# Macaron layer, one core: the last mixture layer's tiles come from two token lists, and the last batch's norm, gate and list are made inside its first five tiles

## The chip, the cores and the metric

One core of one Trainium2 chip runs the whole kernel. The metric is the device time of one execution in microseconds (us), median of the runs. Every time in the trace is in us from the span's start.

## The reference

T = 4 batches x 256 tokens, each a row of H = 512 float32 values. Three residual layers follow each other:

```python
def ffn(x):                                  # x is already normalised
    logits = x @ W_gate + b_gate             # 8 experts
    _, top_idx = top_k(logits, 2)
    y_all = relu(einsum('bsd,edh->bseh', x, W_e) + b_e)
    return take_along_axis(y_all, top_idx[..., None], axis=2).mean(axis=2)

x = x + 0.5 * ffn(layernorm(x))
x = x + attention(layernorm(x))              # one head of width 128
x = x + 0.5 * ffn(layernorm(x))
```

## The kernel before, in words

The kernel is written by hand for five engines: each has its own program (`@block.sync`, `gpsimd`, `scalar`, `tensor`, `vector`), and semaphores order them. The order in which a program is written is the order in which its engine works, so a wait holds up all that stands behind it on that engine. Tokens are kept in 8 blocks of 128 (two for each batch).

A mixture layer (`experts`) doesn't multiply each token by all experts. First the tokens are routed. For each batch: normalise (`moments`, `deviations` on GpSimd, `normalise`), store the rows to `xn_dram`, transpose (`transpose_xn`), make the logits (`gate`, `transpose_logits`), choose two experts (`choose`), count the rank of each pair (token, expert) in its expert (`count`, `pick_rank`, `split_rank`). When all four batches are counted, `route` gives each expert its whole number of 128-row tiles, marks for each pair its tile and row, and 16 small matmuls (`token_list`, with `row_hots` and `mark`) turn the marks into a list: for each tile row the token (`tok`) and the place of its result (`place`). There are NS = 23 tiles, which is the most that can be needed.

Then `experts` does for each tile: a gather by an indirect DMA that GpSimd issues (`gather`, three buffers `xg`), four transposes (L745), a split into a high and a low part (`xt_hi` by ScalarE L563, `xt_lo` by VectorE L1106), 12 matmuls of 128x512 (L768), the bias (VectorE L1114; for the last NB = 2 tiles of each layer by two more matmuls, L760, in TensorE), relu (ScalarE L573) and a scatter to `z_dram` (GpSimd L456). The transposes of tile t + 1 stand ahead of the product of tile t.

Attention is a pipeline over four batches. While batch b is attended, the layer norm and the gate of batch b - 1 for the last layer are done between its steps; those of the last batch come after the attention, and then the routing (VectorE's `route(1)`, the chain from L937 to L1095), in which TensorE has little to do but `warm_up` matmuls that fill the time (L671). TensorE's clock is granted by the chip, at 2.4 or 1.2 GHz (1.00 or 0.50 in the column PEclk).

The end: each token has two results, one from its lower and one from its upper expert. SyncE waits for as many scatters as tiles can hold lower rows (`wait_scatters(1, 0)`), loads those rows in four DMAs of 512 KB over the expert weights that are no longer used (L383), waits for the scatters of the upper rows, loads these in four more, and VectorE adds both to `x` (L1247, L1252). SyncE stores the 8 blocks of `x` (L386, 256 KB each).

## Time and profile before

| what | us |
|---|---|
| runs: median (lowest, highest) | 284.85 (283.98, 286.76) |
| the profiled execution | 284.29 |
| its span | 282.5 |
| TensorE busy with matmuls | 242.9 (86%) |
| VectorE busy | 167.5 (59%) |
| GpSimd busy | 118.7 (42%) |
| ScalarE busy | 102.7 (36%) |
| mean granted clock | 0.96 |

The profiled execution takes 1.8 us more than its span, before and behind it. A busy TensorE is here often busy with fillers or with tiles that carry no rows, so the shares say little; what counts is which engine another waits for in each stage. In a timeline row the columns are the start, the busy time, engine, line and tile, and in brackets the idle time ahead of it with what ended it.

### The profile page before, as it was taken

The page shows a single profiled execution, that of the slowest core. Times are in us where ns is not written, and L with a number is a line of the kernel's source. Part 1 is how long each engine was busy: PE and PEld are TensorE (multiplying, and loading weights), DVE is VectorE, ACT ScalarE, POOL GpSimd, SP SyncE. Part 2 cuts the span into 40 slices and gives each one's busy share as a digit, 9 for nine tenths or more (in the row PEclk, how much of TensorE's full clock was granted, in tenths as well). Part 3 has the DMA queues.
Part 4 walks back from the last instruction along what each step waited for, and adds up shares of the span by engine and source line. Part 5 has one row for each costly group of instructions (what it writes and reads, how often), then busy time and mean ns, then how long its engine had stood idle before and what let it go on. Part 6 is the DMA issues. An engine that isn't in the chain of part 4 may idle for free. (4 is left out here: it accounts for less than half of the span.)

```text
span 282.5 us, 4850 instructions
## 1 busy us (share of the span) xinstructions
PE 242.9 (86%) x1298; PEld 179.9 (64%) x1299; DVE 167.5 (59%) x410; ACT 102.7 (36%) x183; POOL 118.7 (42%) x135
## 2 busy tenths in 40 slices
PE   6676697989999999989999977548999999999850
PEld 2343265867888887748787944325888888888530
DVE  4589946977434444755788869781543343443690
ACT  1987414544343333213344443201334333334110
POOL 4200463764655664324233500014566566564230
PEclk9999999899999999999999999559999999999996
DMA  7999259983444456323401021105344444447993
GB/s 249 386 392 395 105 155 371 412 324 109 158 148 135 130 153 234 105 78 143 148 3 74 0 78 74 75 0 150 110 162 158 151 131 149 148 145 251 331 329 134
DMA packets 22788, 49.37 MB, mean 175 GB/s; under 512 B 4332, under 2 KB 4972, under 8 KB 22512
## 3 DMA queue, kind: packets, MB, share of 16 engines
q1 hardware_dynamic: 13712, 26.55, 25.9%
q0 software_dynamic: 7360, 20.46, 22.3%
q10 hardware_dynamic: 1696, 2.11, 2.0%
q8 instruction: 10, 0.16, 0.2%
q14 instruction: 10, 0.08, 0.1%
HBM read 34.42 MB, written 18.35 MB: 187 GB/s over the span
## 5 line engine op out<-in xcount | busy, mean ns | idle before, releaser
L456 POOL DMA_INDIRECT z_dram<-yrow,place x46 | 50.0, 1087 | 61.5 <-ACT yrow L573 44.1
L448 POOL DMA_INDIRECT xg<-xn_dram,tok x46 | 47.2, 1026 | 49.5 <-DVE tok L1095 33.2
L1106 DVE TENSOR_TENSOR xt_lo<-tp_ps,xt_hi 128x512 fp32r<-128x512 f32 x46 | 31.8, 691 | 56.9 <-ACT xt_hi L563 55.7
L573 ACT ACTIVATE yrow<-ypre 128x512 f32<-128x512 f32 x42 | 26.6, 632 | 85.4 <-issue 44.5
L563 ACT ACTIVATE xt_hi<-tp_ps 128x512 fp32r<-128x512 f32 x46 | 26.7, 581 | 15.1 <-PE tp_ps L745 15.1
L745 PE MATMUL tp_ps<-ident,xg 128*128 128x128 f32 x184 | 28.1, 276 | 3.8 <-DMA xg<-xn_dram,tok 3.8
L768 PE MATMUL y_ps<-whi,xt_hi 128*128 x96 | 28.9, 422 | 2.3 <-ACT xt_hi L563 2.0
L745 PEld LDWEIGHTS tp_ps<-ident,xg 128*128 128x128 f32 x184 | 22.7, 142 | 11.9 <-DMA xg<-xn_dram,tok 6.4
L768 PE MATMUL qk_ps<-whi,xt_hi 128*128 x88 | 26.7, 425 | 0.8 <-DVE wlo L304 0.3
L768 PE MATMUL y_ps<-whi,xt_lo 128*128 x96 | 27.1, 405 | 0.0
L768 PE MATMUL y_ps<-wlo,xt_hi 128*128 x96 | 26.8, 402 | 0.0
L441 POOL TENSOR_TENSOR rstd<-var_eps,neg_half 128x2 f32<-128x2 f32 x12 | 8.8, 730 | 40.1 <-DVE var_eps L944 40.1
L768 PE MATMUL qk_ps<-whi,xt_lo 128*128 x88 | 24.1, 396 | 0.0
L768 PE MATMUL qk_ps<-wlo,xt_hi 128*128 x88 | 23.9, 393 | 0.0
L1114 DVE TENSOR_TENSOR ypre<-y_ps,be_bc 128x512 f32<-128x512 f32 x22 | 15.2, 691 | 11.9 <-PE y_ps L768 9.8
L768 PEld LDWEIGHTS y_ps<-whi,xt_lo 128*128 128x128 f32 x96 | 18.5, 194 | 4.2
L768 PEld LDWEIGHTS y_ps<-wlo,xt_hi 128*128 128x128 f32 x96 | 18.4, 191 | 4.3
L671 PE MATMUL rk_ps<-ones 128*128 128x512 bf16 x63 | 18.8, 453 | 2.3 <-POOL neg_half L410 2.3
L768 PEld LDWEIGHTS y_ps<-whi,xt_hi 128*128 128x128 f32 x96 | 16.5, 189 | 6.5 <-issue 4.5
L1114 DVE TENSOR_TENSOR ypre<-qk_ps,be_bc 128x512 f32<-128x512 f32 x20 | 13.8, 692 | 10.7 <-PE qk_ps L768 8.6
L304 DVE TENSOR_TENSOR wlo<-raw,whi 128x1024 fp32r<-128x1024 f32 x16 | 19.0, 1216 | 0.5 <-ACT whi L506 0.5
L768 PEld LDWEIGHTS qk_ps<-wlo,xt_hi 128*128 128x128 f32 x88 | 16.6, 189 | 3.9
(130 smaller groups left out, 342.1 us busy)
## 6 DMA issues: line engine op xcount, KB each, us to landing
raw<-in_L_ffn_W_e_dram SPq DMA_DIRECT2D x16, 512.0 KB, 9.1
z_rows<-z_dram SPq DMA_DIRECT2D x6, 512.0 KB, 3.3
x<-in_L_attn_x_dram SPq DMA_DIRECT2D x8, 256.0 KB, 3.7
be_bc<-in_L_ffn_b_e_dram SPq DMA_DIRECT2D x2, 1024.0 KB, 12.2
xn_dram<-xn ACTq DMA_DIRECT2D x8, 256.0 KB, 2.1
whi<-z_dram SPq DMA_DIRECT2D x4, 512.0 KB, 4.6
wlo<-z_dram SPq DMA_DIRECT2D x4, 512.0 KB, 8.1
out_dram<-x SPq DMA_DIRECT2D x8, 256.0 KB, 3.3
```

Of the source, the lines that this page charges most:

```text
L304: eng.tensor_tensor(half(wlo, n), half(raw, n), half(whi, n).bitcast(F32), ALU.subtract).then_inc(done, 1)
L441: pool.tensor_tensor(rstd[:, s:s + TB], var_eps[:, s:s + TB], neg_half[:], ALU.pow).then_inc(rstd_made, 1)
L448: pool.indirect_dma_start(out=xg[:, t % XG, :], out_offset=None, in_=xn_dram[f][:, :], in_offset=bass.IndirectOffsetOnAxis(ap=tok[:, t:t + ...
L456: pool.indirect_dma_start(out=z_dram[f][:, :], out_offset=bass.IndirectOffsetOnAxis(ap=place[:, t:t + 1], axis=0), in_=yrow[:, t % YB, :], ...
L563: act.activation(xt_hi[:, t % 2, :], tp_ps[(n0 + t) % 2][:], ACT.Copy).then_inc(tp_copied, 1)
L573: act.activation(yrow[:, t % YB, :], ypre[:, t % 2, :] if t < NY else y_ps[t % 2][:], ACT.Relu, scale=HALF_MEAN).then_inc(yrow_made, 1)
L671: pe.matmul(bank[:], ones[:], ones[:].unsqueeze(1).broadcast_to([P, 4, P]), start=True, stop=True)
L745: last = pe.transpose(tp_ps[(n0 + t) % 2][:, c * P:(c + 1) * P], xg[:, t % XG, c * P:(c + 1) * P], ident[:])
L768: last = pe.matmul(y_ps[t % 2][:], rows[:, t % 2, c * P:(c + 1) * P], w[:, bass.ds(e * WE + c * H, H)], start=(n == 0), stop=(rows is xt_l ...
L1106: dve.tensor_tensor(xt_lo[:, t % 2, :], tp_ps[(n0 + t) % 2][:], xt_hi[:, t % 2, :].bitcast(F32), ALU.subtract).then_inc(xt_made, 1)
L1114: dve.tensor_tensor(ypre[:, t % 2, :], y_ps[t % 2][:], be_bc[:, bass.ds(e * H, H)], ALU.add).then_inc(ypre_made, 1)
```

## The change

- **Two lists.** NA = 5 tiles can be filled with whole tiles from batches 0 to 2 alone, whatever the routing: 12 columns of 128 pairs less 127 left over for each of 8 experts, rounded up to tiles. When batch 2 is counted, `slots_early` gives experts 0 to 4 upward their full tiles up to five, and a small list of 12 matmuls (into `v_ps`) names their rows. What the first list took is marked, and a second list of 18 tiles takes the rest (`leave_early`, `tile_starts`, `slots`, `tokens(2)`).
- **Inside the first five tiles** of the last layer stand the last batch's norm (ahead of tile 0 on VectorE), its transposes and gate (tile 0 on TensorE), its logits and counts (tile 1), and the second list (tile 3). The three warm-up matmuls behind the first transposes are gone. GpSimd issues two gathers, computes the last batch's deviations, and goes on with gathers 2 and 3; before gather 5 it waits for the second list.
- **The last batch of attention** is written in another order on TensorE and VectorE: batch 2's moments stand ahead of batch 3's score maximum, both waiting rank splits are done in one with twice the columns, and batch 3's attention result is added to its first block before `slots_early` and to its second behind it.
- **The end.** Before it loads the lower rows, SyncE waits until all 23 gathers of the last layer have landed.
- **The first layer.** TensorE adds the bias only for the last tile (NY = 22 for layer 0, 21 for layer 1); VectorE does it for tile 21.
- Buffers of the last layer (`xg_late`, `xt_hi_late`, and so on) lie elsewhere, so that attention can still be running; its result rows use the slots of `xn`. Loops start at tile 5 instead of 2.

```diff
-    NB = 2
-    NY = NS - NB
+    NY = (NS - 1, NS - 2)
+    JA = (NT - TB) * TOP_K
+    NA = -(-(JA * P - E * (P - 1)) // P)
...
+        LISTS = [(0, NS, J, g_ps), (0, NA, JA, v_ps), (NA, NS - NA, J, g_ps)]
...
-        HEADS, STEP = (E, 2), 6
+        HEADS, STEP = (E, NA), 6
...
             for k in range(TOP_K):
+                if k == 0:
+                    for s in range(XG):
+                        sp.wait_ge(gathered[s], 16 * 2 * slot_uses(XG, s))
                 wait_scatters(1, k)
...
+                listed(f, norm_no[("g1", NT - TB)] if f else NT)
                 for t in range(XG + 1):
+                    if f and t == 2:
+                        deviations("g1", B - 1)
                     gather(f, t)
                 for t in range(NS):
+                    if f and t + XG + 1 == NA:
+                        listed(2, len(norms))
                     if t + XG + 1 < NS:
                         gather(f, t + XG + 1)
                     scatter(f, t)
...
+                def inside(t):
...
+                    if f and t == 0:
+                        transpose_xn("g1", B - 1)
+                    if f and t == 1:
+                        transpose_logits(1, B - 1)
+                    if f and t == 3:
+                        token_list(2)
+                    if f and t == NA - 1:
+                        next_transposes(t + 1)
...
+                    if f and t == 0:
+                        next_transposes(1)
+                        gate(1, B - 1)
+                    if f and t == 1:
+                        count(1, B - 1)
+                        next_transposes(2)
...
+            b = B - 1
+            dve.wait_ge(x_att, TB * b)
+            moments("g1", b - 1)
+            score_max(b)
+            normalise("g1", b - 1)
+            choose(1, b - 2)
+            invert_sums(b)
+            split_rank(1, b - 3, 2)
+            row_hots(1, b - 3, 2)
+            choose(1, b - 1)
+            add_attention(b, 0, 1)
+            slots_early()
+            row_hots(1, b - 1)
+            add_attention(b, 1)
+            tokens(1)
             dve.wait_ge(x_att, TB * B)
-            moments("g1", B - 1)
-            normalise("g1", B - 1)
-            choose(1, B - 2)
...
+            moments("g1", b)
+            tile_experts(1)
+            normalise("g1", b)
+            leave_early()
             experts(1)
```

TensorE, from the last rank count to the second product of the last layer, before (`rk_ps` holds the ranks, `g_ps` the logits and the list, `tp_ps` the transposed rows, `y0_ps` and `qk_ps` the two product banks):

```order
L722 MATMUL rk_ps<-onehot,ones 128x8
L733 MATMUL g_ps<-mark,row_hot 128x46 x16
L671 MATMUL rk_ps<-ones 128x512 x10
L745 MATMUL tp_ps1<-ident,xg 128x128 x4
L671 MATMUL rk_ps<-ones 128x512 x3
...
L745 MATMUL tp_ps0<-ident,xg 128x128 x4
L768 MATMUL y0_ps<-whi,xt_lo 128x512 x4
L745 MATMUL tp_ps1<-ident,xg 128x128 x4
```

and now, with the product of tile 0 around the last batch's transposes:

```order
L809 MATMUL v_ps<-mark_a,row_hot 128x10 x12
L745 MATMUL sp_ps<-ones 128x512 x10
L821 MATMUL tp_ps1<-ident,xg_late 128x128 x4
...
L758 MATMUL tp_ps0<-ident,xn 128x128 x4
L758 MATMUL tp_ps1<-ident,xn 128x128 x4
L845 MATMUL y0_ps<-whi,xt_lo_late 128x512 x4
L821 MATMUL tp_ps0<-ident,xg_late 128x128 x4
L771 MATMUL g_ps<-xt_gate,wg 32x256 x4
```

The eight transposes of `xn` and the gate moved from ahead of the list into tile 0, and the transposes of tile 1 now stand behind product 0 instead of inside it.

VectorE at tile 1 of the last layer, now (before, two bias rows and two `xt_lo` rows stood here alone, since the routing was over):

```order
L1277 TENSOR_TENSOR ypre_late<-y_ps,be_bc 128x512
L1082 TENSOR_REDUCE logit<-g_ps 128x16
...
L1130 TENSOR_SCALAR rank_t<-rank_u 128x4
L1269 TENSOR_TENSOR xt_lo_late<-tp_ps,xt_hi_late 128x512
...
L1277 TENSOR_TENSOR ypre_late<-qk_ps,be_bc 128x512
L1256 TENSOR_TENSOR picked<-onehot,excl 128x128
L1258 TENSOR_REDUCE start_t<-picked 128x16
L1259 TENSOR_TENSOR slot_t<-start_t,rank_t 128x16
L1177 TENSOR_TENSOR in_tile<-iota_t,slot_t 128x16x18
```

The choice, the ranks and the tile numbers of the last batch moved in ahead of the low part of tile 2, the marks behind the bias of tile 1.

SyncE ahead of the lower rows' loads, now:

```order
L418 TENSOR_LOAD sent [waits gathered2,sent_made,gathered1,gathered0]
```

Before it, the same row waited for `sent_made` alone; the register loads of the counts and all eight row loads stand behind it.

## Rows read from the trace of the kernel before

**Rows 1.** Chain of work that ended last: start us, us, what.

```profile
189.69 3.30 DMA xg<-xn_dram,tok
...
198.50 2.80 PE qk_ps L768 x12
201.29 0.44 PE tp_ps L745 x4
...
258.53 5.97 DMA z_dram<-yrow,place
```

**Rows 2.** Timeline of VectorE, last batch of attention: start us, us, operation [idle].

```profile
166.08 0.69 DVE L1206 TENSOR_REDUCE smax<-sp_ps 128x2 f32<-128x512 f32 x1 [0.34 <-PE sp_ps L826]
...
166.88 1.28 DVE L937 BATCH_NORM_STATS2 stats<-x 128x6 f32<-128x512 f32 x2
...
168.41 0.17 DVE L944 TENSOR_SCALAR var_eps<-mv 128x2 f32<-128x2 f32 x1
...
170.42 0.22 DVE L971 TENSOR_REDUCE logit<-g_ps 128x16 f32<-128x64 f32 x1
...
171.73 0.18 DVE L1000 TENSOR_TENSOR picked<-onehot,rk_ps 128x32 f32<-128x32 bf16 x1
...
172.57 0.69 DVE L1033 TENSOR_TENSOR row_hot<-iota_r,slot_r 128x512 bf16<-128x512 bf16 x1
```

**Rows 3.** Timeline of VectorE, the routing behind the last batch.

```profile
184.68 0.19 DVE L1000 TENSOR_TENSOR picked<-onehot,rk_ps 128x32 f32<-128x32 bf16 x1
...
187.69 0.68 DVE L1033 TENSOR_TENSOR row_hot<-iota_r,slot_r 128x512 bf16<-128x512 bf16 x1
...
189.23 0.18 DVE L1095 TENSOR_SCALAR tok<-place 128x23 uint32<-128x23 uint32 x1
```

**Rows 4.** Timeline of TensorE, last batch of attention and product 0.

```profile
168.45 0.44 PE L704 MATMUL g_ps<-ident,logit_t 128*128 128x128 f32 x2 [1.84 <-ACT logit_t L537]
...
170.01 1.13 PE L842 MATMUL sp_ps<-pt,v 128*128 128x256 f32 x4 [0.69 <-ACT pt L653]
...
194.57 1.19 PE L768 MATMUL y_ps<-whi,xt_hi 128*128 x4
```

**Rows 5.** Timeline of TensorE, first layer's last two tiles.

```profile
112.25 1.02 PE L760 MATMUL qk_ps<-be_bc,ident 128*128 x2
...
115.91 1.02 PE L760 MATMUL y_ps<-be_bc,ident 128*128 x2
```

**Rows 6.** Timelines of GpSimd and VectorE, from the first layer to attention.

```profile
121.12 0.98 POOL L456 DMA_INDIRECT z_dram<-yrow,place  x1 [2.21 <-ACT yrow L573]
122.11 0.74 POOL L441 TENSOR_TENSOR rstd<-var_eps,neg_half 128x2 f32<-128x2 f32 x1
...
119.03 0.17 DVE L944 TENSOR_SCALAR var_eps<-mv 128x2 f32<-128x2 f32 x1
```

**Rows 7.** Windows of 1 us: busy PE, PEld, DVE, ACT, POOL; PEclk; DMA share; GB/s.

```profile
177.00:178.00 1.00, 0.00 (x0) 0.00 (x0) 0.57 (x2) 0.00 (x0) 0.29 (x1) 0.95 0.00 0
...
191.00:192.00 1.00, 1.00 (x5) 0.36 (x3) 0.00 (x0) 0.00 (x0) 0.95 (x1) 0.72 0.54 90
```

**Rows 8.** The end: timelines of SyncE, GpSimd and TensorE.

```profile
254.88 0.88 SPq L383 DMA_DIRECT2D whi<-z_dram  x2
...
256.62 0.98 POOL L448 DMA_INDIRECT xg<-xn_dram,tok  x1 [0.30 <-PE tp_ps L745]
...
263.70 0.66 PE L745 MATMUL tp_ps<-ident,xg 128*128 128x128 f32 x4 [1.11 <-DMA xg<-xn_dram,tok]
```

**Rows 9.** Windows of the end, columns as in rows 7.

```profile
254.90:259.00 4.10, 4.10 (x22) 3.35 (x21) 2.07 (x3) 1.20 (x3) 2.46 (x3) 1.00 0.74 206
259.00:264.50 5.50, 4.24 (x22) 3.05 (x20) 2.08 (x3) 1.86 (x4) 1.55 (x2) 1.00 1.02 394
264.50:266.00 1.50, 1.44 (x5) 0.88 (x6) 0.98 (x2) 0.49 (x1) 0.99 (x1) 1.00 0.62 130
266.00:278.00 12.00, 6.11 (x25) 4.32 (x23) 9.15 (x12) 1.19 (x2) 2.44 (x2) 0.95 0.94 345
```

More of the change, by code:

```diff
@@ L82, in macaron_kernel @@
         be_bc = sb("be_bc", [P, E * H])
+        with ExitStack() as late:
+            xg_late = sb("xg_late", [P, XG, H], at=late)
+            xt_hi_late = sb("xt_hi_late", [P, 2, H], F32R, at=late)
         wqkv = sb("wqkv", [P, NC, 3 * D])
@@ L112, in macaron_kernel @@
         incl = sb("incl", [P, E])
+        bounds = sb("bounds", [P, 2, E])
+        full = sb("full", [P, E])
+        taken = sb("taken", [P, E])
         rank_f = sb("rank_f", [P, J])
@@ L851, in project_out @@
                 for q in range(TB):
+                    if q and between is not None:
+                        between()
                     pe.matmul(y_ps[q][:], ot[:, q * P:(q + 1) * P], wo[:], start=True, stop=True
@@ L891, in _ @@
                 transpose_prob(b)
[L892 to L893 removed]
+                project_v(b + 1)
                 mix_v(b)
@@ new lines, in tokens @@
+            def tokens(n):
+                first, tiles, _, bank = LISTS[n]
+                part = slice(first, first + tiles)
+                dve.wait_ge(list_done, n + 1)
+                link(dve.tensor_scalar(place_lo[:, part], list_at(tiles, bank)[:, 0, :], float(NO_PAIR), None,
+                                       ALU.add))
+                link(dve.tensor_tensor(place[:, part], list_at(tiles, bank)[:, 1, :], place_lo[:, part], ALU.add))
+                dve.tensor_single_scalar(tok[:, part], place[:, part], T - 1, ALU.bitwise_and
+                                         ).then_inc(tok_made, 1)
@@ L1062, in route, with leave_early, tile_starts @@
+            def leave_early():
+                step(dve.tensor_tensor(taken[:], bounds[:, 1, :], bounds[:, 0, :], ALU.subtract))
+                link(dve.tensor_scalar(out_a[:], out_a[:], -float(OUT), float(OUT), ALU.mult, ALU.add))
+                link(dve.tensor_tensor(rank_t[:, 0:JA], rank_t[:, 0:JA], out_a[:], ALU.add))
+            def tile_starts(f):
                 pick_rank(f, B - 1)
@@ L1071, in route @@
                 dve.wait_ge(dve_step, tile_step)
-                tile_step = step(dve.tensor_tensor_scan(incl[:], ntile[:], zeros_e[:], 0.0, ALU.add, ALU.add))
+                if f:
+                    link(dve.tensor_tensor(full[:], ntile[:], taken[:], ALU.subtract))
+                tile_step = step(dve.tensor_tensor_scan(incl[:], full[:] if f else ntile[:], zeros_e[:], 0.0,
+                                                        ALU.add, ALU.add))
                 dve.wait_ge(dve_step, rank_step)
@@ L1207, in _, with invert_sums, add_attention @@
                 dve.tensor_scalar(nmax[:], smax[:], -SCALE, None, ALU.mult).then_inc(nmax_made, 1)
+            def invert_sums(b):
+                dve.wait_ge(prob_made, TB * (b + 1))
+                link(dve.reciprocal(pinv[:], psumrow[:]))
+            def add_attention(b, first=0, end=TB):
+                for q in range(first, end):
+                    i = TB * b + q
+                    dve.wait_ge(bo_added, i + 1)
+                    dve.wait_ge(wo_done, i + 1)
+                    dve.scalar_tensor_tensor(out=x[:, i, :], in0=y_ps[q][:], scalar=pinv[:, q:q + 1],
+                                             in1=x[:, i, :], op0=ALU.mult, op1=ALU.add).then_inc(x_att, 1)
+            for b in range(B - 1):
+                score_max(b)
                 if b:
```

371 lines of the change are left out of this document (229 added, 142 removed).

## The prediction

> **What bounds the kernel now.** I read the chain of waits first, then the timelines of the stages that the change touches, then windows of the end. The chain [rows 1] runs on TensorE through the last layer: a tile is 12 matmuls of 2.80 us and four transposes of 0.44, a pitch of 3.24, without gaps. Ahead of that it leaves TensorE. The first gather takes 3.30 us (issued 189.69, landed 193.0), and product 0 starts at 194.57 [rows 4]. What it waited for is VectorE's routing: its last step `tok` ends at 189.41 [rows 3]. At the other end the chain leaves TensorE at the scatter of 258.53, the last one whose rows the end waits for; four scatters follow it, of tiles that carry no rows. From 259 on the DMA engines are what is full: 394 GB/s, then 345 until 278 [rows 9]. So three places can give time: how early product 0 starts and how densely the first tiles follow, the hand-over from the first layer to attention, and the bytes at the end.
>
> **Part A: first layer, bias of tile 21.** From the start of tile 21 to that of tile 22 TensorE needs 3.66 us (112.25 to 115.91) [rows 5]; transposes are not in it, so against a plain product of 2.80 [rows 1] the two bias matmuls cost 0.86. Is TensorE on the path there? GpSimd's `rstd` of attention's first blocks starts at 122.11, at the end of scatter 22 (121.12 + 0.98), though `var_eps` was ready at 119.20 [rows 6]. Scatter 22 waits for the relu behind product 22, so 0.86 less there is 0.86 less for attention. VectorE gets the bias in exchange and its moments come about 1.2 us later, at 120.4, still ahead of 121.25, when GpSimd is now free. I take **-0.86** (bounds 0, if something else holds attention, and -0.86).
>
> **Part B: how early product 0 starts.** I follow VectorE on the axis of before.
> - Batch 2's result is added at 165.74, where the idle of 0.34 before `smax` begins. The moments now come first: 166.88 to 168.58 is 1.70 us, so they end at 167.45; `smax` and its scale take 0.80 and some 0.1 more: 168.4, where before it was 167.0 [rows 2]. The softmax of batch 3 is 1.4 later. Before, the prob transposes waited behind a logit transpose that was kept until 168.45 [rows 4]; now that copy stands ahead of the softmax, so only 0.8 of the 1.4 is left on TensorE. Batch 2's transposes now stand ahead of the mix, under ScalarE's copy, for another 0.2: the mix starts at 171.0 instead of 170.01 [rows 4], and the count of batch 1 behind it is ready at 172.2.
> - VectorE has been idle for 1.3 us by then. Both rank splits in one: 0.84 (171.73 to 172.57), row-hots of twice the columns 1.3 (one is 0.69): 174.4. Choosing for batch 2: 1.31 (170.42 to 171.73) [rows 2]: 175.7. The first attention add, 0.75: 176.4.
> - `slots_early` with its row-hots: before, the like stretch was 184.68 to 188.37, 3.7 us [rows 3]. Now three small dependent steps are added (0.2 each), and the two marks have 60 columns instead of 368, some 0.6 less: 3.6, to 180.0. The second attention add to 180.75, then three steps of 0.2 for the list, of which TensorE's 12 matmuls are hidden by the add: `tok` at 181.4, **8.0 us earlier**.
> - The gather keeps its 3.30 [rows 1]: product 0 at 186.5 instead of 194.57.
>
> The clock is the condition. Before it fell at the end of the window of 177 to 178, in which TensorE did nothing, and came back in that of 191 to 192, some 3 us into the list's matmuls and ten warm-ups [rows 7]. Now the list starts near 179.9 and the ten warm-ups end near 184.3, so I expect 2.4 GHz back just before product 0.
>
> **Part C: the first tiles.** Before, product 6 ends 7 x 3.24 behind 194.57, at 217.25. Now 186.53 + 22.68 = 209.2, plus what is put in and what is waited for.
> - Put in on TensorE: eight transposes 0.9, gate 0.6, logit transposes 0.25, count 0.25, second list 0.45: 2.4.
> - Waits: tiles 1, 2 and 4 find their `xt_hi` not yet copied, since their transposes or ScalarE's turn come late (0.3, 0.3, 0.6). The count waits 0.3 for VectorE's choice. Gather 5 is issued only behind the second list: list done near 201.9, `tok` 202.5, gather issued 202.8, landed 206.1, 0.9 after TensorE needs it. Gather 6 stands behind gather 5 and the held scatter 1 on GpSimd (1.0 + 0.3 each, as all gathers and scatters there), lands at 208.7, 1.1 late; gather 7 is in time. Together 3.5.
>
> What is queued behind the new wait on GpSimd is scatter 1 and all later gathers; tile 4's relu needs scatter 1, but only at 208. Product 6 ends at 215.2, so of the 8.0 only **-2.0** is left (bounds: -5.6 with no waits; 0 if the list is 2 us later, see below).
>
> **Part D: the end.** All that follows moves with TensorE; this part is what the new SyncE wait adds to it. Before, the lower loads were issued at 254.88, and gather 22, issued 256.62, landed so late under them that TensorE stood 1.11 us [rows 8]; scatter 258.53 took 5.97 us to land [rows 1]. The wait takes both delays away. But gather 22 feeds a tile without rows, so its 1.11 is worth nothing. The earlier landing of the scatter releases the upper loads some 3 us earlier, only they now find the lower loads ahead of them. So I count bytes. From 254.9 to 278 the windows of rows 9 moved 4.1 x 206 + 5.5 x 394 + 1.5 x 130 + 12 x 345 = 7.35 MB: lower rows, upper rows and output, 2.1 MB each, and four gathers or scatters of 0.26. Now the 6.3 MB start at gather 22's landing, 256.62 + 3.30 = 259.9, plus an estimated 0.4 for three register loads and 1.2 from issue to flow (the window of 264.5 to 266, which begins with the upper loads' issue, has only 130 GB/s): 261.5. At 370 GB/s, between the two full windows' 394 and 345, they need 17.0; the rest of scatter 18 adds 0.3, waits of the stores for VectorE's adds up to 0.5: 278.8 to 279.3, against 278.1. I take **+0.9**. Bounds: -0.6, if all runs at 394 GB/s (16.0, to 277.5); +2.5, if all the 0.85 MB that before moved ahead of 259 [rows 9] cost their time at 345 GB/s again.
>
> What the Trainium skill says of this (DMA: Bandwidth & Descriptors, section "Issuing engines are not separate DMA queues"): transfers from SyncE, ScalarE and GpSimd all run on the same 16 engines and interleave. By it the late loads win no bandwidth, they only leave the earlier half-full stretch unused. The trace agrees: share 0.74 from 254.9 to 259 with both queues at work, 1.02 after it.
>
> **The sum.** -0.86 - 2.0 + 0.9 = -1.96. Against the profiled execution, 284.29, that is 282.3. The median of the runs is 0.56 above that execution; I take half of this on: **282.6**.
>
> **The rivals.**
> 1. *The end costs nothing.* Part D at 0 or a little below: the hole at 264.5 to 266 (130 GB/s, 1.0 us at full rate) is filled, and the rate of loads alone, 394, holds for most of the bytes instead of 345 [rows 9]. For it: the DMA engines would be full from 261 to the end. Against it: the bytes. 284.29 - 2.9 = 281.4, with the median's offset 281.7, just faster by 1%.
> 2. *The second list is late.* Every step of it is dependent work on VectorE, ScalarE and TensorE between tiles, and each us lands on gather 5 and so on TensorE, one to one. If it is 2 us late, part C is 0: 284.3, and 284.6 with the offset. For it: I counted four hand-overs between engines from single durations. Against it: each piece has a row.
> 3. *Slower: the clock falls a batch early.* Now TensorE is idle from 166.9 to 169.5 for the softmax, 2.6 us, where before it was 1.84 [rows 4] and the clock held; at 178 an idle time of like length did not leave it up [rows 7]. If it falls at 169.5, prob transposes, batch 2's transposes, mix and count, 2.5 us at 2.4 GHz, take twice that, all on the way to the list. If it also is not back when product 0 starts, its first 8 matmuls lose 1.9. Together +4.4, so -1.96 turns to +2.4: 286.7 (287.0 with the offset). It decides from a loss of 2.0 on, which is the first half of it nearly alone.
>
> **How the numbers follow.** Forecast 0.44 (281.6 to 283.7), rival 1 0.26, rival 2 0.17, rival 3 0.10, anything else on the slow side 0.03. Faster by over 1% (below 282.0, about what a measurement of this kernel can tell from no change): most of rival 1 and a fifth of the forecast, 0.32. Slower by over 1%: rival 3 and the rest, with a margin for a part D at its upper bound, 0.14. Within 1%: 0.54. Range: from 280.2 (rival 1 with two of part C's waits gone) to 285.8 (rival 2 with half of rival 3's first step).
>
> **What would show it.** In the trace after: `rstd` of attention's first blocks 0.9 earlier (A); the first gather issued 8 us earlier relative to batch 2's last add, product 0 likewise (B); gaps ahead of products 1, 2 and 4 and ahead of tiles 5 and 6, 3.5 us over the first seven tiles, none from tile 7 on (C); gather 22 landing in 3.3 us, SyncE's lower loads then, and a DMA share near 1 until the output is out, about 1 us later relative to tile 18's scatter (D). I am wrong if product 0 starts less than 7 us early, if PEclk shows 0.50 before 174 or beyond product 0's start, or if TensorE stands for more than 5 us in the first seven tiles.

## The result, and the profile after

The kernel before takes 285.54 us (median of 20 runs, 283.57 to 288.22), the changed kernel 284.48 (20 runs, 282.92 to 289.6). The ratio is 0.9953, 95% interval 0.9931 to 0.9975: 1.3 us faster (0.7 to 2.0), where 2.25 were forecast against the median shown then (284.85 to 282.6). The ratio leaves out disturbed runs with a lower granted clock (five of the changed kernel's 20), so it isn't the quotient of the two medians. The profiled execution after takes 283.61 us with a span of 281.7 (before 284.29 and 282.5).

**Part A** (timelines of GpSimd and VectorE, as in [rows 6]):

```profile
116.81 1.47 POOL L514 DMA_INDIRECT z_dram<-yrow,place  x1 [2.24 <-ACT yrow L637]
119.55 0.98 POOL L514 DMA_INDIRECT z_dram<-yrow,place  x1 [1.28 <-ACT yrow L637]
120.55 0.75 POOL L499 TENSOR_TENSOR rstd<-var_eps,neg_half 128x2 f32<-128x2 f32 x1
...
119.72 0.17 DVE L1055 TENSOR_SCALAR var_eps<-mv 128x2 f32<-128x2 f32 x1
```

From scatter 21 (116.81) to `rstd` it takes 3.74 us. In the trace of before the same two stand at 117.48 and 122.11, 4.63 apart. `var_eps` comes later than before, but still ahead of the end of scatter 22. From `rstd` to the start of batch 2's last attention add it takes 42.88 us in both traces, so the 0.89 arrives there whole.

**Part B** (timeline of TensorE over the gap of batch 3's softmax, and a window with the columns of [rows 7]):

```profile
167.83 1.11 PE L942 MATMUL sp_ps<-ident,prob 128*128 128x128 f32 x4 [2.45 <-ACT prob L685]
168.73 1.91 PE L758 MATMUL tp_ps<-ident,xn 128*128 128x128 f32 x8
170.44 1.31 PE L950 MATMUL sp_ps<-pt,v 128*128 128x256 f32 x4
...
168.00:171.00 3.00, 3.00 (x14) 2.91 (x15) 1.15 (x11) 1.45 (x3) 0.00 (x0) 0.50 0.31 118
```

Behind the gap of 2.45 us the granted clock (sixth column of the window, 0.50) is 1.2 GHz, and eight transposes take 1.91 instead of 1.04. `tok` starts at 180.87, the first gather at 181.83, product 0 at 186.89: 7.7 earlier than in [rows 4], of which 1.6 were already there at batch 2's last attention add (163.42 against 164.99, from part A and from where the executions started).

**Part C** (the first tiles on TensorE, then GpSimd over the same time):

```profile
186.89 1.18 PE L845 MATMUL y_ps<-whi,xt_hi_late 128*128 x4 [0.83 <-ACT xt_hi_late L627]
...
202.25 0.57 PE L809 MATMUL g_ps<-mark,row_hot 128*128 128x36 bf16 x16
...
203.70 1.08 PE L845 MATMUL y_ps<-whi,xt_hi_late 128*128 x4
...
207.11 0.66 PE L821 MATMUL tp_ps<-ident,xg_late 128*128 128x128 f32 x4 [1.42 <-DMA xg_late<-xn_dram,tok]
...
209.65 0.65 PE L821 MATMUL tp_ps<-ident,xg_late 128*128 128x128 f32 x4 [0.94 <-DMA xg_late<-xn_dram,tok]
210.71 1.20 PE L845 MATMUL qk_ps<-whi,xt_hi_late 128*128 x4 [0.41 <-issue]
```

```profile
203.73 0.98 POOL L506 DMA_INDIRECT xg_late<-xn_dram,tok  x1 [7.82 <-DVE tok L1193]
205.01 1.02 POOL L514 DMA_INDIRECT z_dram<-xn,place  x1 [0.30 <-issue]
206.34 0.98 POOL L506 DMA_INDIRECT xg_late<-xn_dram,tok  x1 [0.31 <-ACT xn L637]
```

Gather 5 is issued behind the second list, then GpSimd issues the scatter that it had held, and only then gather 6. TensorE stands for both: 1.42 ahead of tile 5's transposes, 0.94 and 0.41 around tile 6's. Product 7 starts at 217.14, 30.25 behind product 0. Before it was 23.04 (194.57 to 217.61), so of the 7.7 only 0.5 is left.

**Part D**, the end. The first rows are SyncE's loads, then its register loads, then GpSimd's gather 22 and last scatter:

```profile
262.06 0.88 SPq L440 DMA_DIRECT2D whi<-z_dram  x2
262.99 0.97 SPq L440 DMA_DIRECT2D wlo<-z_dram  x2
265.75 0.90 SPq L440 DMA_DIRECT2D whi<-z_dram  x2
...
L418 SPq TENSOR_LOAD <-sent x12: 260/272/778, 67.7 to 265.1; - x12
...
255.94 0.98 POOL L506 DMA_INDIRECT xg_late<-xn_dram,tok  x1 [0.30 <-issue]
...
271.04 1.94 POOL L514 DMA_INDIRECT z_dram<-xn,place  x1 [1.88 <-ACT xn L637]
```

Gather 22 lands at 259.83, as its row in the chain says (255.94, 3.89). The lower loads go out at 262.06, so the three register loads between took 2.2 us, where the prediction has 0.4. The DMA engines are busy to about 280.2, where before it was 278.1 (windows of 1 us, first of after, then of before; the last columns are the DMA share and GB/s):

```profile
280.00:281.00 1.00, 0.00 (x0) 0.00 (x0) 0.00 (x0) 0.00 (x0) 0.00 (x0) 0.50 0.24 92
```

```profile
278.00:279.00 1.00, 0.00 (x0) 0.00 (x0) 0.00 (x0) 0.00 (x0) 0.00 (x0) 0.50 0.07 25
```

Yet the program ends 0.8 earlier. What ends it stands in no view that the prediction read. These are instructions of the last barrier, found under the program's outermost line, before (L57) and after (L62). The numbers are the duration in ns, then the start in us:

```profile
L57 POOLq DRAIN  x1: 9013/9013/9013, 273.3 to 273.3; - x1
L57 SPq COMPARE_BRANCH  x1: 41/41/41, 279.2 to 279.2; - x1
```

```profile
L62 POOLq DRAIN  x1: 9752/9752/9752, 270.8 to 270.8; - x1
L62 SPq COMPARE_BRANCH  x1: 41/41/41, 281.3 to 281.3; - x1
```

Before, SyncE had seen the last store land by 279.2, and then the program waited for GpSimd, whose DRAIN lasted to 282.3. After, GpSimd is through at 280.6 and SyncE comes last, at 281.3. In both, DRAIN ends 7.6 us behind the end of the last scatter's issue (273.51 + 1.20; 271.04 + 1.94).

### The profile page after: what moved, and what is told of

The parts are those of the page before. It is cut to its first block, busy times and chain, and to the rows that moved or that the text cites. A ratio compares the mean times of both kernels' runs of the same rounds, so it can differ in the third digit from the quotient of the medians.

```text
span 281.7 us, 4837 instructions
## 1 busy us (share of the span) xinstructions
PE 240.1 (85%) x1302; PEld 178.2 (63%) x1303; DVE 171.0 (61%) x428; ACT 103.3 (37%) x184; POOL 120.4 (43%) x136
## 2 busy tenths in 40 slices
DMA packets 22790, 49.38 MB, mean 175 GB/s; under 512 B 4333, under 2 KB 4973, under 8 KB 22513
## 3 DMA queue, kind: packets, MB, share of 16 engines
q1 hardware_dynamic: 13712, 26.55, 25.9%
## 4 chain that ended last, share of the span: by engine, by line
PE 58%; DMA 14%; DVE 12%; issue 5%; ACT 4%; SPq 2%; POOL 1%; DVEq 1%; POOLq 0%; ACTq 0%
PE qk_ps L845 17%; PE y_ps L845 17%; PE tp_ps L821 5%; PE qk_ps L916 5%; DMA xg<-xn_dram,tok 4%; DMA xg_late<-xn_dram,tok 4%; PE tp_ps L758 3%; DMA whi<-z_dram 3%; PE v_ps L925 3%; DMA raw<-in_L_ffn_W_e_dram 2%; DMA x<-in_L_attn_x_dram 2%; DVE row_hot L1144 2%; PE sp_ps L950 1%; DVE stats L1048 1%; PE rk_ps L745 1%
## 5 line engine op out<-in xcount | busy, mean ns | idle before, releaser
L514 POOL DMA_INDIRECT z_dram<-yrow,place x23 | 26.4, 1149 | 29.3 <-ACT yrow L637 26.7
L506 POOL DMA_INDIRECT xg<-xn_dram,tok x23 | 24.8, 1080 | 28.0 <-DVE tok L1193 20.8
L506 POOL DMA_INDIRECT xg_late<-xn_dram,tok x23 | 22.6, 981 | 33.0 <-DVE tok L1193 22.9
L1269 DVE TENSOR_TENSOR xt_lo_late<-tp_ps,xt_hi_late 128x512 fp32r<-128x512 f32 x23 | 15.9, 691 | 26.9 <-ACT xt_hi_late L627 26.9
L1269 DVE TENSOR_TENSOR xt_lo<-tp_ps,xt_hi 128x512 fp32r<-128x512 f32 x23 | 15.9, 691 | 24.2 <-ACT xt_hi L627 24.2
L514 POOL DMA_INDIRECT z_dram<-xn,place x16 | 17.9, 1116 | 17.9 <-ACT xn L637 17.0
L1048 DVE BATCH_NORM_STATS2 stats<-x 128x6 f32<-128x512 f32 x24 | 15.7, 684 | 4.4 <-DMA x<-in_L_attn_x_dram 4.2
L572 ACT ACTIVATE whi<-raw 128x1024 fp32r<-128x1024 f32 x16 | 16.3, 1048 | 1.6 <-DMA raw<-in_L_ffn_W_e_dram 1.6
L845 PE MATMUL y_ps<-whi,xt_hi_late 128*128 x48 | 14.4, 421 | 1.2 <-ACT xt_hi_late L627 1.2
L916 PE MATMUL qk_ps<-xt_att,wqkv 128*128 128x256 f32 x64 | 14.9, 386 | 0.4 <-ACT xt_att L611 0.4
```

What stands on the lines that cost most here:

```text
L506: pool.indirect_dma_start(out=xg_at(f, t % XG), out_offset=None, in_=xn_dram[f][0:T - S if f and t < NA else T, :], in_offset=bass.Indirec ...
L514: pool.indirect_dma_start(out=z_dram[f][:, :], out_offset=bass.IndirectOffsetOnAxis(ap=place[:, t:t + 1], axis=0), in_=yrow_at(f, t % YB), ...
L572: act.activation(half(whi, n), half(raw, n), ACT.Copy).then_inc(hi_made, 1)
L845: last = pe.matmul(y_ps[t % 2][:], rows[:, c * P:(c + 1) * P], w[:, bass.ds(e * WE + c * H, H)], start=(n == 0), stop=(rows is lo and c == ...
L916: last = pe.matmul(qk_ps[:, j * S:(j + 1) * S], wqkv[:, c, j * D:(j + 1) * D], xt_att[:, c, :], start=(c == 0), stop=(c == NC - 1))
L1048: read.append(step(dve.bn_stats(stats[:, s + i, :], x[:, TB * b + i, :])))
```

## The experiments

All ratios are to the kernel before, of the same call. Single calls have intervals of 0.3 to 0.8% to either side, as wide as most effects, so the intervals between instructions of the profiled executions are read beside them. In the expectations, theory 1 is that the program ends at the later of GpSimd's DRAIN and SyncE's last wait; theory 2 is the prediction's, that the end follows the bytes.

**E1: the kernel before without its last scatter.** Tile 22 carries no rows; the scatter and its wait are left out.

```diff
-                    scatter(f, t)
+                    if not (f and t == NS - 1):
+                        scatter(f, t)
```

> The kernel before, without the scatter of the last tile (tile 22, which carries no rows; the last wait of SyncE counts one less). Theory 1: the execution ends at the later of two ends. One is GpSimd's drain at the end of the program, which in both traces ends 7.6 us behind its last scatter (before: 273.51 + 1.20 to 282.3; changed kernel: 271.04 + 1.94 to 280.55). The other is SyncE's, behind the last store's landing (279.2 and 281.3). In the kernel before GpSimd's decides by 3.1 us. Then here the last scatter is that of tile 21 (269.87 + 1.24), its drain ends at 278.7, SyncE decides at 279.2, and the span is 279.5: 3.0 us shorter, ratio 0.989. Theory 2, the one of the prediction: the end follows the bytes of loads and stores, with a fixed piece behind them; then nothing is gained, 282.4, ratio 1.000.

Measured 0.9853 (0.9773 to 0.9933), from few runs. An instruction that moves no row was worth 4 us (2 to 6.5), where theory 1 has 3. The profiled execution doesn't show the gain: TensorE stood 1.65 for gather 22, the clock was 0.50 for a while behind it, and so tile 21's scatter, now the last one, came late.

```profile
274.90 3.23 POOL L456 DMA_INDIRECT z_dram<-yrow,place  x1 [6.18 <-ACT yrow L574]
```

DRAIN ended at 285.7, again 7.5 behind the end of this issue, and the span at 285.9; SyncE was there at 282.5.

**E2: the changed kernel without SyncE's wait for the gathers.**

```diff
-                if k == 0:
-                    for s in range(XG):
-                        sp.wait_ge(gathered[s], 16 * 2 * slot_uses(XG, s))
```

> The changed kernel without SyncE's wait for the last gathers; the lower loads stand behind the count of scatters alone, as before. Both theories: lower loads issued near 254, traffic ends near 278.1, as before, about 2 us earlier than in the changed kernel; gather 22 lands late again and TensorE stands some 1.1 us. Theory 1 (the later of GpSimd's drain and SyncE's end): scatter 22 comes 1.1 later, its drain ends at 281.5 to 281.8, so the span is 281.6 to 281.9, no gain over the changed kernel's 281.7, ratio to the kernel before 0.995 to 0.998. Theory 2 (bytes): 279.6, ratio 0.988.

Measured 0.9977 (0.9927 to 1.0028), span 281.2: theory 1 (0.988 is outside).

```profile
L62 POOLq DRAIN  x1: 8812/8812/8812, 272.2 to 272.2; - x1
L62 SPq COMPARE_BRANCH  x1: 41/41/41, 278.3 to 278.3; - x1
```

SyncE is 3.0 earlier than in the changed kernel, and the program waits for GpSimd to 281.0. The trace has something else that the text on the clock below needs. The clock, up when product 0 started, fell 1 us into it (sixth column of the window), and four matmuls took 1.87 where they took 1.07 in part C's trace:

```profile
186.03 1.87 PE L842 MATMUL y_ps<-wlo,xt_hi_late 128*128 x4
...
187.00:188.00 1.00, 1.00 (x5) 0.70 (x4) 0.00 (x0) 0.00 (x0) 0.00 (x0) 0.50 0.73 231
```

**E3: SyncE's six register loads ahead of that wait.**

```diff
+            sent_late = [scatter_counts(1, k) for k in range(TOP_K)]
             for k in range(TOP_K):
...
-                wait_scatters(1, k)
+                wait_scatters(1, k, sent_late[k])
```

> The changed kernel with SyncE's six register loads of the scatter counts moved ahead of the wait for the last gathers (in the trace three of them took 259.91 to 262.06, behind that wait). Both theories: the lower loads go out some 2.1 us earlier, at 259.9, and the traffic ends near 278.2. Theory 1 (the later of two ends): GpSimd's drain, 280.55, now decides; span 280.7 to 281.0, 0.7 to 1.0 less than the changed kernel, ratio to the kernel before 0.992. Theory 2 (bytes): 279.6, 2.1 less, ratio 0.988.

Measured 0.9912 (0.9866 to 0.9958), span 280.8. From gather 22's issue to the lower loads it takes 3.91 (256.76 to 260.67) instead of 6.12, and the two ends now lie together, at 280.4 and 280.5. This doesn't tell the theories apart: the interval holds 0.992 and 0.988, and from gather 22's issue the end comes 1.8 earlier than in the changed kernel, between the two forecasts, since DRAIN came 1.0 earlier as well.

**E4: warm-ups in the softmax gap.**

```diff
             transpose_logits(1, b - 2)
+            pe.wait_ge(v_made, B)
+            warm_up(10, v_ps)
             transpose_prob(b)
```

> The changed kernel with ten warm-up matmuls of 512 columns in TensorE's idle gap of 165.4 to 167.8, in which it waits for the softmax of batch 3 and behind which PEclk is 0.50 until 171. Theory A: the gap made the clock fall and the low clock cost the list 1.2 us. Then PEclk stays 1.00 from 168 to 171, the stretch from prob transposes to the mix's end takes 1.3 us less (about 2.6 instead of 3.9), tok comes 1.2 us earlier relative to batch 2's last add (15.7 instead of 16.9), and as each us in the first list passes to all behind it, product 6 too is 1.2 earlier and the span 1.0 to 1.2 shorter (280.6, ratio 0.991). Rival B: VectorE, not TensorE, is what the first list waits for in that stretch (it was the later one by 0 to 0.3 us); then the clock comes back but tok moves by less than 0.4. Rival C: the gain is there at tok but gone at product 6, since the second list is bound by something else.

Measured 1.0006 (0.9958 to 1.0055): no gain, and the forecast 0.991 is outside. (One of its twelve runs took 300.6 us.) Its trace does show what theory A says (PEclk 1.00, `tok` 16.0 behind the last add's start instead of 17.45), but so do E2 and E3, which have no warm-ups. So the fall isn't fixed by the program. All traces together follow below.

**E5: the kernel before with the wait alone** (the lines of E2, added).

> The kernel before, with part D of the change alone: SyncE waits for the last gathers ahead of the lower loads. Counted from the issue of gather 22: in the kernel before SyncE's end came 22.6 us behind it and GpSimd's drain ended 25.7 behind it; in the changed kernel 25.4 and 24.6. Theory 1 (the execution ends at the later of the two): gather 22 lands in about 3.9 us, TensorE doesn't stand for it, GpSimd's last scatter comes 1.1 earlier, SyncE's end 2.8 later; the end comes 25.4 us behind gather 22 instead of 25.8, span 282.1, ratio 0.998 to 1.000. Theory 2 (bytes alone, as in the prediction's part D, with the 2.15 us that three register loads were seen to take): traffic and span 2.2 to 2.8 later, ratio 1.008 to 1.010.

Measured 0.9965 (0.9921 to 1.001). Theory 2 with its 1.008 is outside. The span was 285.0 and not 282.1. Of this, 1.2 us were there at gather 22's issue (257.80 instead of 256.62), after a fall of the clock in attention. The rest came behind it: SyncE's end was 26.8 behind that issue and not 25.4, since the traffic behind the lower loads is not equally fast in all executions.

**E6: E2 and E1 together, on the changed kernel.**

> The changed kernel without SyncE's wait for the gathers and without the scatter of tile 22 (no rows in it; the last wait of SyncE counts one less). It moves not a byte less than the run without the wait. Theory 1 (the later of GpSimd's drain and SyncE's end): the last scatter is tile 21's, its drain ends near 277.7, SyncE's end near 278.5 decides; span 278.5 to 278.8, about 2.5 us less than without the wait alone (281.2), ratio to the kernel before 0.987 to 0.989. Theory 2 (bytes): the same as without the wait alone, 281.2, ratio 0.998.

Measured 0.9862 (0.9815 to 0.991), 1.2% below E2's ratio (of another call) with the same bytes (49.38 MB in both traces; the empty scatter is 80 packets without data):

```profile
L62 POOLq DRAIN  x1: 9002/9002/9002, 269.6 to 269.6; - x1
L62 SPq COMPARE_BRANCH  x1: 41/41/41, 278.7 to 278.7; - x1
```

DRAIN now ends 7.55 behind tile 21's scatter, at 278.6, and SyncE at 278.7. Theory 2's 0.998 is outside. With the second table below, in which the last instruction comes 0.1 to 0.5 behind the later of the two ends in all 20 traces, this settles it for theory 1.

**E7: part A undone.** `NY = (NS - 2, NS - 2)`.

> The changed kernel with part A undone: tile 21's bias of the first layer again by two matmuls on TensorE. If part A was worth what two matmuls cost, the way from product 21's first matmul to tile 22's is 3.66 instead of 2.8, rstd of attention's first blocks comes 0.86 later, and so does all behind it: span 0.86 longer than the changed kernel (282.5), ratio to the kernel before 0.998. Rival: VectorE, which is rid of the bias, lets its moments come 1.2 earlier and the two cancel: no difference from the changed kernel (ratio 0.995).

Measured 1.0003 (0.9955 to 1.0051). Scatter 21 to `rstd` is 4.61 again (118.36 to 122.97), and 42.88 from there to the last add, so in the trace the rival is wrong; the ratio alone leaves it open.

**E8: the second list one group of matmuls earlier in product 3.**

```diff
+                        if w is wlo and f and t == 3 and between is not None:
+                            token_list(2)
```

> The changed kernel with the 16 matmuls of the second list one group earlier in product 3: ahead of the four with wlo instead of ahead of those with xt_lo. The trace shows its marks and row-hots ready at 201.02 and the list only at 202.25; the wlo group starts at 201.33. If gather 5 hangs on the list one to one: list, tok and gathers 5 and 6 0.92 earlier, tiles 5 and 6 wait 0.92 less together, product 6 starts 26.1 behind product 0 instead of 27.0, and the span is 0.9 shorter, ratio to the kernel before 0.992. Rival: VectorE's turn (its xt_lo and bias of tiles 2 and 3) or GpSimd's scatter is what gather 5 waits for; then the list is earlier and gather 5 by less than 0.3, ratio 0.995. In both the clock may fall or not in the gaps at 165 and 175, which the profile shows and which is taken off.

Measured 0.9986 (0.9953 to 1.0019). In the trace gather 5 is issued 16.10 behind product 0 instead of 16.84, TensorE stands 0.61 for it instead of 1.42 but 1.13 for gather 6, and products 0 to 7 take 29.63 instead of 30.25. So 0.6 of the 0.9 arrives in the trace. The time doesn't show it: the forecast 0.992 is outside the interval, and the changed kernel isn't in this call to compare with.

**E9: scatters 1 and 2 ahead of the wait for the second list.**

```diff
                     if f and t + XG + 1 == NA:
+                        scatter(f, t)
+                        scatter(f, t + 1)
                         listed(2, len(norms))
```

(and not a second time below in the loop).

> The changed kernel with GpSimd's scatters 1 and 2 issued ahead of the wait for the second list, so that gathers 5 and 6 follow it back to back. In the trace of the changed kernel gather 5 was issued at 203.73, scatter 1 at 205.01, gather 6 at 206.34, and TensorE stood 1.42, 0.94 and 0.41 ahead of tiles 5 and 6. If those waits are gathers 5 and 6 being late one to one: gather 6 is issued 1.3 behind gather 5 instead of 2.6, the second and third wait go, product 6 starts 25.8 to 26.1 behind product 0 instead of 27.0, and the span is 0.9 to 1.3 shorter than the changed kernel's: ratio to the kernel before 0.991. Rival: scatter 2 (its relu) is not ready and holds both gathers; then gather 5 comes later than 16.8 behind product 0 and nothing is won: 0.995 or above.

Measured 0.9993 (0.9958 to 1.0029): the rival's first half.

```profile
205.57 0.98 POOL L514 DMA_INDIRECT z_dram<-yrow_late,place  x1 [2.36 <-ACT yrow_late L640]
206.86 0.99 POOL L506 DMA_INDIRECT xg_late<-xn_dram,tok  x1 [0.30 <-issue]
...
210.19 0.69 PE L824 MATMUL tp_ps<-ident,xg_late 128*128 128x128 f32 x4 [2.60 <-DMA xg_late<-xn_dram,tok]
210.60 1.99 PE L848 MATMUL y_ps<-whi,xt_lo_late 128*128 x4
```

Scatter 2 waits for its relu and holds gather 5 to 18.1 behind product 0. TensorE stands 2.60 and, behind that, runs at 1.2 GHz for a while (PEclk 0.50 from 211 to 214; 1.99 for four matmuls instead of 1.18).

**E10, E11, E12: combinations.** E10 is E3, E8, E9 and `NY = (NS - 1, NS - 1)`; E11 adds E4's warm-ups to it; E12 takes SyncE's wait out of it, with its register loads where they were.

> The changed kernel with four edits: scatters 1 and 2 ahead of the wait for the second list; the list's matmuls ahead of product 3's wlo group; SyncE's six register loads ahead of the wait for the gathers; the last layer's tile 21 bias on VectorE as well. Terms from the traces: scatters -1.0, list -0.6, both on all that follows. At the end, counted from the issue of gather 22: SyncE 23.8 instead of 25.4, GpSimd's drain 23.7 less 0.86 for the bias. By theory 1 (the later of the two) SyncE decides: -1.6. Sum -3.2: span 278.5, ratio to the kernel before 0.983 to 0.986. By theory 2 (bytes alone) the end gives -1.65 as well, so this run doesn't tell the two apart; the one without the wait, in the same call, does.

> The combined kernel with the ten warm-up matmuls in TensorE's gap ahead of batch 3's prob transposes. Over the traces so far, with the kernel as it is in that gap, the clock fell there in some executions and not in others, before and after the change; where it fell, tok came 17.5 behind the start of batch 2's last add instead of 16.0. If the warm-ups prevent that: tok 16.0 behind it, and the median 0 to 1.5 us below the combined kernel's (ratio between them 0.995 to 1.0), with fewer runs at the upper end. Rival: the clock falls a little later instead, at products 0 and 1, and gives the same time: ratio equal to the combined kernel's within 0.3%.

> The combined kernel without SyncE's wait for the gathers (register loads where they were). Theory 1: gather 22 lands late under the lower loads and TensorE stands 1.1 us, GpSimd's drain ends 24.4 behind gather 22's issue, SyncE's end is 22.6: the drain decides, the span is 0.6 longer than the combined kernel's (23.8), ratio to the kernel before 0.986 to 0.988. Theory 2 (bytes): the traffic ends 1.2 earlier than in the combined kernel and so does the program, ratio 0.980.

Measured 0.9915 (0.9878 to 0.9952), 0.9945 (0.9909 to 0.9981) and 0.9942 (0.9904 to 0.998). E10 misses its forecast because E9's edit is in it (TensorE stands 2.58 for gather 5). Warm-ups bring nothing again. E12 is 0.8 us above E10, where theory 1 has 0.6 more and theory 2 has 1.2 less, and its trace is on the side of theory 1: SyncE's end is at 280.0, and GpSimd holds to 280.8. (SyncE came 24.2 behind gather 22, not the 22.6 expected.)

**E13: scatter 1 alone ahead of the wait.**

> The changed kernel with scatter 1 alone issued ahead of the wait for the second list (in the run with both, scatter 1 went out 13.3 us behind product 0 and held nobody; scatter 2 went out 16.8 behind it and held gather 5). Then gather 5 is issued at its time of the changed kernel, 16.8 behind product 0, and gather 6 1.3 behind it instead of 2.6. If TensorE's waits ahead of tile 6's transposes (0.94) and product 5 (0.41) are this lateness: they go, product 6 starts 25.8 to 26.1 behind product 0 instead of 27.0, and the ratio to the changed kernel of the same call is 0.996 to 0.997. Rival: the two gathers in flight together slow each other and gather 5 lands later, as in the run with both; then product 6 stays at 27.0 or above and the ratio at 1.0.

Measured 0.996 (0.9922 to 0.9997), the same as the changed kernel in this call (E15). The trace has the forecast effect:

```profile
202.71 0.99 POOL L506 DMA_INDIRECT xg_late<-xn_dram,tok  x1 [2.44 <-DVE tok L1195]
204.01 0.97 POOL L506 DMA_INDIRECT xg_late<-xn_dram,tok  x1 [0.30 <-issue]
...
206.20 0.66 PE L823 MATMUL tp_ps<-ident,xg_late 128*128 128x128 f32 x4 [1.52 <-DMA xg_late<-xn_dram,tok]
...
207.68 0.65 PE L823 MATMUL tp_ps<-ident,xg_late 128*128 128x128 f32 x4
```

Two gathers back to back don't hurt each other here (the second's wait of 0.94 is gone), and product 6 starts 26.07 behind product 0 instead of 27.04. In this trace SyncE came 26.6 behind gather 22, which takes the gain back; in the medians a gain of 0.3% is below what these intervals resolve.

**E14, E17, E18: the second combination.** E3, E8, E13 and `NY = (NS - 1, NS - 1)`; E18 is E14 again, E17 is it with the warm-ups.

> The combined kernel with scatter 1 alone ahead of the wait, instead of scatters 1 and 2 (the others of its four edits as they were). In the combined kernel TensorE stood 2.60 for gather 5 and PEclk fell to 0.50 behind it, and product 6 came 28.0 behind product 0. Now product 6 comes 25.2 to 25.6 behind product 0 (27.0, less 1.0 to 1.2 for the scatter and 0.6 for the list), the end 23.8 behind gather 22's issue instead of 25.4: 3.0 less than the changed kernel, span 278.7 where that has 281.7, ratio to the kernel before 0.984 to 0.987.

> The second combined kernel with the ten warm-up matmuls in TensorE's gap ahead of batch 3's prob transposes. If they keep the clock up and nothing falls instead: tok 16.0 behind the start of batch 2's last add (17.3 in e14, where the clock fell), ratio to the second combined kernel of this call 0.996 to 0.999. Rival, as in e11: the clock falls later instead, at products 0 and 1, ratio 1.0 or above.

> The second combined kernel again, with all its rounds. As in e14, ratio to the kernel before 0.984 to 0.989; the end 24.2 behind gather 22's issue, GpSimd's drain at 23.0 and SyncE at 23.8.

Measured 0.9858 (0.9822 to 0.9895), 0.9804 (0.9753 to 0.9854) and 0.9797 (0.9742 to 0.9851), six runs each. This kernel beats both, by 1.4 to 2.0% the kernel before. One of E14's six took 355.7 us; there is no trace of it, and it stays unexplained. Products 0 to 7 take 28.54 in E14, 1.71 less than after the change: 0.62 of E8 and 0.97 of E13 add up. E18's trace ends as expected behind gather 22 (DRAIN 23.0, SyncE 23.3), but its products 0 to 7 take 29.86, since the clock was low in product 0.

**E15: the changed kernel again.**

> The changed kernel itself, as a control of this call. Ratio to the kernel before 0.993 to 0.998. In its profiled execution the two intervals measured so far hold: rstd to the start of batch 2's last add 42.88; from there to tok 16.0 where PEclk stays 1.00 until 175, 17.5 where it falls at 167 to 172. The end comes 25.2 to 25.6 behind gather 22's issue and SyncE decides it.

Measured 0.996 (0.9922 to 0.9998). In this execution the clock stays up from 168 to 171. It is the better one to hold against the profile of before, where it stayed up too:

```profile
168.00:171.00 3.00, 2.48 (x23) 2.23 (x24) 1.81 (x14) 2.05 (x6) 0.00 (x0) 1.00 0.32 121
```

**E16: the kernel before with part A alone.**

> The kernel before with part A alone: the first layer's tile 21 gets its bias on VectorE. If part A is worth its two matmuls: rstd of attention's first blocks comes 3.74 behind scatter 21's start instead of 4.63, everything behind it 0.87 earlier, ratio 0.997. Rival: nothing in the time, since VectorE's later moments hold attention: ratio 1.000.

Measured 0.9974 (0.9938 to 1.001). Scatter 21 to `rstd` is 3.77 (119.07 to 122.84). The time fits 0.997 and doesn't exclude 1.000.

**All traces side by side.** From the start of batch 2's last attention add, in us. The second column is the clock behind TensorE's gap (1.84 in the old order, 2.45 in the new, filled in E4, E11 and E17). "Low" is a clock of 0.50 in all or part of product 0.

| kernel | clock behind the gap | at product 0 | to `tok` | products 0 to 7 | add to product 7 |
|---|---|---|---|---|---|
| before | up | up | 24.24 | 23.04 | 52.62 |
| before, E1 | fell | up | 26.53 | 23.07 | 55.29 |
| before, E5 | fell | up | 26.51 | 23.06 | 55.05 |
| before, E16 | fell | up | 26.53 | 23.10 | 55.37 |
| changed | fell | up | 17.45 | 30.25 | 53.72 |
| changed, E6 | fell | up | 17.29 | 30.40 | 53.59 |
| changed, E15 | up | up | 16.00 | 30.30 | 52.22 |
| changed, E7 | up | up | 16.02 | 30.42 | 52.35 |
| changed, E2 | up | low | 16.00 | 31.94 | 53.84 |
| changed, E3 | up | low | 15.99 | 32.92 | 55.23 |
| E4 (warm) | up | up | 16.00 | 30.63 | 52.52 |
| E8 | fell | up | 17.60 | 29.63 | 53.22 |
| E9 | fell | up | 17.60 | 31.17 | 54.69 |
| E10 | fell | up | 17.60 | 31.24 | 54.68 |
| E11 (warm) | up | low | 16.01 | 32.26 | 54.14 |
| E12 | up | up | 16.01 | 31.22 | 53.15 |
| E13 | fell | up | 17.41 | 29.28 | 52.63 |
| E14 | fell | up | 17.34 | 28.54 | 51.68 |
| E17 (E14, warm) | up | low | 16.01 | 30.29 | 52.17 |
| E18 (E14 again) | fell | low | 17.02 | 29.86 | 52.83 |

From the issue of gather 22, in us (SyncE: start of its last COMPARE_BRANCH):

| kernel | SyncE | GpSimd's DRAIN | last instruction |
|---|---|---|---|
| before | 22.6 | 25.7 | 25.9 |
| before, E16 | 22.2 | 26.9 | 27.2 |
| E1 (before, no scatter 22) | 23.1 | 26.2 | 26.4 |
| E5 (before, wait) | 26.8 | 25.2 | 27.2 |
| changed | 25.4 | 24.6 | 25.8 |
| changed, E15 | 25.8 | 24.7 | 26.2 |
| changed, E7 | 26.9 | 24.9 | 27.3 |
| E4 | 25.6 | 24.2 | 26.0 |
| E8 | 25.2 | 24.1 | 25.6 |
| E9 | 25.5 | 24.2 | 25.9 |
| E13 | 26.6 | 25.1 | 26.9 |
| E2 (no wait) | 22.6 | 25.3 | 25.5 |
| E6 (no wait, no scatter 22) | 22.1 | 22.0 | 22.5 |
| E3 (loads ahead) | 23.7 | 23.6 | 24.0 |
| E10 | 23.9 | 23.0 | 24.2 |
| E11 | 23.9 | 23.1 | 24.3 |
| E12 (no wait) | 24.2 | 25.1 | 25.3 |
| E14 | 23.8 | 23.0 | 24.2 |
| E17 | 24.4 | 23.3 | 24.8 |
| E18 | 23.3 | 23.0 | 23.7 |

## Why the prediction was right or wrong

- **Part A, -0.86: right** in the traces: 0.89 in the trace after and 0.86 in E16, given back in E7. No single ratio resolves it.
- **Part B, product 0 8.0 earlier: right but for 0.4.** With the clock up in both (before; E15), `tok` is 8.2 earlier and product 0 7.66. The half us goes between `tok` and the first gather, 0.95 instead of 0.46; the gather waits for eight more semaphores behind `tok`'s, but so it did before, and why it takes longer stays open.
- **The clock (rival 3): both halves came, each in some executions, and the first not only in the new order.** The prediction took the 1.84 gap of [rows 4] as one over which the clock holds, and 2.45 as one over which it may fall. The fall came in 8 of 13 profiled executions of the changed order without warm-ups, and in 3 of 4 of the old order, 1.84 gap and all: [rows 4] are of an execution in which it happened to hold. So the longer gap isn't shown to be the cause. Where the clock falls it costs 2.3 us in the old order and 1.0 to 1.6 in the new (2.5 was the price forecast). The second half, a low clock in product 0, came in 5 of the 16 traces of the changed order (2 of them with warm-ups) and in none of the 4 of the old. In E3 the clock wasn't back yet, as the rival has it; in the other four it had come back and fell again. It costs 1.0 to 2.7 us in products 0 to 7 against like kernels with the clock up; the forecast price was 1.9. So the new order loses less by the first fall, and can lose by a second one that the old order never showed. The prediction named a PEclk of 0.50 before 174 as a sign of being wrong, and it was there. The Trainium skill ("TensorE: Matmul & The Clock Gate", Part 1) says of a kernel's start that one kernel measures a different number of slow matmuls from run to run. The traces show the like in the middle of one: 8 of 13 with the same program in that gap, 5 without.
- **Part C, -2.0 left of B's 8.0: this is the first step that failed.** B and C together give -0.3 to -0.4 with the clock up in both (52.62 to 52.35 and 52.22) and about -1.4 where it fell in both (55.05 to 53.6 and 53.7). E2 and E3, with the low clock in product 0, had 53.84 and 55.23. The mean of the six traces of this order is 1.1 below that of the four old ones, a rough figure. Up to product 4 the sum was right, partly by luck: 16.81 from product 0, against 12.96 + 2.4 + 1.5 = 16.9. But the idle rows up to there give 0.8 and not 1.5 (the 0.6 ahead of tile 4 never came), so what was put in took some 3.1 and not 2.4. The failing term is the two waits for gathers 5 and 6, put at 0.9 and 1.1: from product 4 to product 7 it takes 13.44, where 10.16 would be with no wait, so 3.3 instead of 2.0. The idle rows give 1.42 for gather 5, 1.35 for gather 6, and leave 0.5 that no row names. For gather 5 a step was missed: the list stands between product 3's wlo and xt_lo groups, not where its marks are ready (201.02; it ran at 202.25). So gather 5 is issued 16.84 behind product 0 and not 16.3; E8 brings it to 16.10. Gather 6's delay behind the held scatter was in the prediction and was a little larger; E13 shows that 0.97 of it could be had back.
- **Part D, +0.9: wrong, and it is the larger error of method.** The failing step is "So I count bytes", and with it "gather 22 feeds a tile without rows, so its 1.11 is worth nothing". The delay of SyncE was mis-sized too (register loads 2.15 and not 0.4; its end came 2.8 to 4.3 later). But SyncE had 3.1 us to spare, because GpSimd's DRAIN ended the program, 7.6 behind the issue of the last scatter, rows or no rows. Gather 22's 1.11 was on that path and is what the wait gave back. Together about 0: from gather 22's issue to the end -0.1 and +0.3 in two executions of the changed kernel, +1.4 in E7, +1.3 in E5. Without the wait the same stretch took 25.9 in one execution and 27.2 in another (before, E16), so single traces don't give this term to better than 1 us.
- **Rival 1 (the end costs nothing)** had the right number for part D, for a reason that wasn't in it. **Rival 2**, a second list late by 2 us, came to a quarter: gather 5's issue was 0.6 later behind product 0 than forecast.
- **The sum.** -0.9 (A), -0.4 to -1.4 (B and C, by the clock), 0 (D): -1.3 to -2.3, and -2.0 with the mean of the traces for B and C. Measured -1.3, interval -0.7 to -2.0. That the forecast was no further off is luck. The errors had opposite signs: the +0.9 for D, which was about 0, made up for half of the 1.6 that C lacked with the clock up. Without that the forecast would have been nearer to -2.9.

## What to carry to other kernels

Compare the end of the chain of waits with the span before anything is reckoned from it: here the chain stopped at 275.41 and the span at 282.5, and the 7 us between held the engine that set the end. A GpSimd program that issues indirect DMAs should issue its last one early where DRAIN is the later end, and a scatter without rows was not free there (E1, E6). Where an order is opened for a late wait, put ahead of the wait only what is already ready (E13), not what comes next in the list (E9).

## What the runs showed of the hardware

- GpSimd's DRAIN at the end of the program ends 7.5 to 8.2 us behind the end of the issue of the last indirect DMA in 19 of the 20 traces (8.9 in E7). The program's last instruction comes 0.1 to 0.5 us behind the later of this end and SyncE's, in all 20. The scatter with rows of [rows 1] landed in 5.97. That DRAIN waits for the DMA's completion is a guess; that it hangs on the last issue is shown by E6 and borne out by E1's time.
- A SyncE wait on counts that another engine wrote cost 0.7 us for each register: TENSOR_LOAD 0.27, a register operation 0.15, and the issue around them; three of them took 2.15 us ahead of the loads.
- TensorE's granted clock behind the same gap of 2.45 us was 0.50 in some executions of one program and 1.00 in others. With the gap filled by matmuls it was 1.00 in 3 of 3 traces (5 of 13 without), and in 2 of the 3 it was 0.50 in product 0 instead (3 of 13 without). No time was won in three comparisons (1.0006 against the changed kernel's 0.9953 of another call; 0.9945 against 0.9915; 0.9804 against 0.9797).
